# Self attention keys in a ring of three units, loads a unit ahead, and the first cross unit's chunks spread over two units by a table

### What does this kernel compute?

```python
x = _L0_xattn_ref(x, ctx_768, ...)            # first layer: 8 heads of 256 over 1601 keys; before the part that is changed
x = cross_attn(layernorm(x, ln1_g, ln1_b), layernorm(x, ln1_g, ln1_b), q1_w, k1_w, v1_w, o1_w, o1_b) + x   # self: 512 keys
x = cross_attn(layernorm(x, ln2_g, ln2_b), context, q2_w, k2_w, v2_w, o2_w, o2_b) + x                      # cross: 1601 keys
x = geglu_ff(layernorm(x, ln3_g, ln3_b), ff1_w, ff1_b, ff2_w, ff2_b) + x

def cross_attn(x, ctx, qw, kw, vw, ow, ob):    # x [4, 512, 256], H = 16 heads of DH = 16
    q, k, v = heads(linear(x, qw)), heads(linear(ctx, kw)), heads(linear(ctx, vw))   # [b, 16, n, 16]
    sim = einsum('bihd,bjhd->bhij', q, k) * DH ** -0.5
    return linear(einsum('bhij,bjhd->bihd', softmax(sim), v), ow, ob)
```

### Which lines change?

Keys of self attention had one ring of ten slots together with those of cross attention, each slot as wide as a cross head (1664 columns). Now self attention has a ring of twelve slots of 512 columns (three units) behind the first six wide slots, with semaphores of its own. Queries and all self keys of unit u + 2 are issued at the first tile of unit u, ahead of the other work of that tile; before, keys of heads 2 and 3 of unit u + 1 were issued at the first tile, and keys of heads 0 and 1 and queries of unit u + 2 at the third. A load of a unit waits for the stack stores of its own half of the heads alone, and for that the order of the splits is q0, k0, q1, k1. Keys of the first cross unit, and of two heads of the next, are issued in unit 12. The chunks follow a table over key tiles: those of units 13, 14 and 15 are spread over the eight tiles of units 12 and 13, and those of unit 16 over seven tiles of units 14 and 15, where they had three tiles of unit 15. All other units keep their places. Query slots stay three.

```diff
-SLOT0 = [CH0[u] + u for u in range(NU + 1)]
-def chunk_goal(u, k):
-    n = chunks_of(u + 1)
-    return min(n, -(-n * (k + 1) // (tiles_of(u) - 1)))
+CHUNKS_AT = [[] for _ in range(GRP0[NU])]
+def issue_chunks(units, first, last):
+    items = [(u, n) for u in units for n in range(chunks_of(u))]
+    sent = 0
+    for now in range(first, last + 1):
+        goal = -(-len(items) * (now - first + 1) // (last - first + 1))
+        CHUNKS_AT[now] += items[sent:goal]
+        sent = goal
+for u in range(1, NU):
+    if u not in (NS - 3, NS - 2, NS - 1, NS):
+        issue_chunks([u], GRP0[u - 1], GRP0[u] - 2)
+issue_chunks([NS - 3, NS - 2, NS - 1], GRP0[NS - 4], GRP0[NS - 2] - 1)
+issue_chunks([NS], GRP0[NS - 2], GRP0[NS] - 2)
+ROWS_AT = {GRP0[u] - 1: u for u in range(1, NU)}
...
+KSLOTS, SELF_UNITS = 10, 3
+SELF_SLOTS = SELF_UNITS * G
+SELF_KEYS = 6 * NKP
...
-EARLY = {"a.t0": 0, "a.t1": 2, "a.q0": 4, "a.q1": 5, "a.k0": 6, "a.k1": 7, "a.v0": 9, "a.v1": 10}
+EARLY = {"a.t0": 0, "a.t1": 2, "a.q0": 4, "a.k0": 5, "a.q1": 6, "a.k1": 7, "a.v0": 9, "a.v1": 10}
...
-        def key_slot(u, i):
-            return (G * u + i) % KSLOTS
+        def keys(u, i, rows, k0, kn):
+            if is_cross(u):
+                at = (G * (u - NS) + i) % KSLOTS * NKP
+            else:
+                at = SELF_KEYS + (G * u + i) % SELF_SLOTS * NQ
+            return ks[0:rows, span(at + k0, kn)]
...
             def load_queries(u):
-                stacks_stored(batch_of(u), ("b.x0", "b.x1") if is_cross(u) else ("a.q0", "a.q1"))
+                half = u % NG * 2 // NG
+                stacks_stored(batch_of(u), [f"b.x{half}" if is_cross(u) else f"a.q{half}"])
...
-                    stacks_stored(batch_of(u), ("a.k0", "a.k1"))
+                    stacks_stored(batch_of(u), [f"a.k{u % NG * 2 // NG}"])
...
                     if k == 0 and u >= 1:
                         sp.wait_ge(s["qk1_done"], G * GRP0[u])
-                        load_key_heads(u + 1, range(2, G))
-                    if k == 2 and u >= 1:
-                        load_key_heads(u + 2, range(2))
                         load_queries(u + 2)
+                        if not is_cross(u + 2):
+                            load_key_heads(u + 2, range(G))
+                        if is_cross(u):
+                            load_key_heads(u + 1, range(2, G))
+                            load_key_heads(u + 2, range(2))
+                    if k == 2 and u == NS - 4:
+                        load_key_heads(NS, range(G))
+                        load_key_heads(NS + 1, range(2))
...
# TensorE, unit(u)
-                        for m in range(sent, upto):
-                            chunk(u + 1, m)
+                        for v, m in chunks[sent:upto]:
+                            chunk(v, m)
...
-                    if following and k == nk - 1:
-                        max_rows1(u + 1)
+                    if now in ROWS_AT:
+                        max_rows1(ROWS_AT[now])
...
# VectorE
             def chunk_maximum1(u, n):
+                if n == 0 and u and not is_cross(u):
+                    dve.wait_ge(s["m1_ready"], u)
...
             def unit(u):
+                for now in range(GRP0[u], GRP0[u + 1]):
+                    if now == GRP0[NS - 2]:
+                        maxima1(NS - 1)
+                    for v, n in CHUNKS_AT[now]:
+                        chunk_maximum1(v, n)
+                        if n == chunks_of(v) - 1 and v != NS - 1:
+                            maxima1(v)
+                    side(now)
```

More of the change, by code:

```diff
@@ L73 @@
 CH0 = [sum(chunks_of(v) for v in range(u)) for u in range(NU + 1)]
-SLOT0 = [CH0[u] + u for u in range(NU + 1)]
-def chunk_goal(u, k):
-    n = chunks_of(u + 1)
-    return min(n, -(-n * (k + 1) // (tiles_of(u) - 1)))
+CHUNKS_AT = [[] for _ in range(GRP0[NU])]
[12 more added lines that the diff above has]
+ROWS_AT = {GRP0[u] - 1: u for u in range(1, NU)}
+SEQUENCE = [("chunk", 0, n) for n in range(chunks_of(0))] + [("rows", 0, 0)]
+for now in range(GRP0[NU]):
+    SEQUENCE += [("chunk", u, n) for u, n in CHUNKS_AT[now]]
+    if now in ROWS_AT:
+        SEQUENCE.append(("rows", ROWS_AT[now], 0))
+SLOT = {item: n for n, item in enumerate(SEQUENCE)}
 SCORE_BANKS, VALUE_BANK, CHUNK_BANKS, SIDE_BANK = (0, 1, 2), 3, (4, 5, 6), 7
 SCORE_DEPTH, CHUNK_DEPTH = len(SCORE_BANKS), len(CHUNK_BANKS)
-KSLOTS, QSLOTS = 10, 3
+QSLOTS = 3
+KSLOTS, SELF_UNITS = 10, 3
+SELF_SLOTS = SELF_UNITS * G
+SELF_KEYS = 6 * NKP
+assert SELF_KEYS + SELF_SLOTS * NQ <= KSLOTS * NKP
 BEFORE, BEHIND = -100, 10 ** 6
 SELF_AT = {1: -12, 2: 2, 3: 14}
-EARLY = {"a.t0": 0, "a.t1": 2, "a.q0": 4, "a.q1": 5, "a.k0": 6, "a.k1": 7, "a.v0": 9, "a.v1": 10}
+EARLY = {"a.t0": 0, "a.t1": 2, "a.q0": 4, "a.k0": 5, "a.q1": 6, "a.k1": 7, "a.v0": 9, "a.v1": 10}
 CROSS_AT = {0: 28, 1: 43, 2: 60, 3: 76}
@@ L96 @@
     p = SELF_AT.get(b)
-    for name, d in (("a.t0", 9), ("a.t1", 11), ("a.q0", 13), ("a.q1", 15), ("a.k0", 17), ("a.k1", 19),
+    for name, d in (("a.t0", 9), ("a.t1", 11), ("a.q0", 13), ("a.k0", 15), ("a.q1", 17), ("a.k1", 19),
                     ("a.v0", 20), ("a.v1", 21)):
@@ L112 @@
     PLACE[key] = BEHIND + n
-BEFORE_BANKS = {"a.t0": 0, "a.t1": 1, "a.q0": 2, "a.q1": 3, "a.k0": 4, "a.k1": 5, "a.v0": 6, "a.v1": 7}
+BEFORE_BANKS = {"a.t0": 0, "a.t1": 1, "a.q0": 2, "a.k0": 3, "a.q1": 4, "a.k1": 5, "a.v0": 6, "a.v1": 7}
 BEHIND_BANKS = {(LATE, "c.y0"): 7, (LATE, "c.y1"): 6, (NB - 1, "c.o0"): 4, (NB - 1, "c.o1"): 5, (NB - 1, "c.t0"): 2,
@@ L244, in program @@
         at[0] = phase_at
-        ks = place("ks", [P, KSLOTS, NKP], BF16)
+        ks = place("ks", [P, KSLOTS * NKP], BF16)
         qs = place("qs", [P, QSLOTS, G, NQ], BF16)
@@ L285, in program @@
         side_free = [sem(f"side_free{i}") for i in range(8)]
-        ks_loaded = [sem(f"ks_loaded{i}") for i in range(KSLOTS)]
+        ks_loaded = [sem(f"ks_loaded{i}") for i in range(SELF_SLOTS)]
+        kx_loaded = [sem(f"kx_loaded{i}") for i in range(KSLOTS)]
         st_stored = [sem(f"st_stored{i}") for i in range(STG)]
@@ L321, in prime, with keys_loaded @@
                 eng.sem_inc(s[n], 16 if n.endswith("_stored") else 1)
-        def key_slot(u, i):
-            return (G * u + i) % KSLOTS
-        def key_uses(u, i):
-            return (G * u + i) // KSLOTS + 1
+        def keys(u, i, rows, k0, kn):
[4 more added lines that the diff above has]
+            return ks[0:rows, span(at + k0, kn)]
+        def keys_loaded(u, i):
+            if is_cross(u):
+                n = G * (u - NS) + i
+                return kx_loaded[n % KSLOTS], n // KSLOTS + 1
+            n = G * u + i
+            return ks_loaded[n % SELF_SLOTS], n // SELF_SLOTS + 1
         def wait_side_free(eng, key):
@@ L517, in load_key_heads @@
                 if not is_cross(u):
-                    stacks_stored(batch_of(u), ("a.k0", "a.k1"))
+                    stacks_stored(batch_of(u), [f"a.k{u % NG * 2 // NG}"])
                 src, n = ((stack_kx, NKP) if is_cross(u) else (stack_k, NQ))
                 for i in heads:
-                    sp.dma_start(ks[0:112, key_slot(u, i), 0:n], src[batch_of(u), u % NG, i].rearrange("r d n -> (r d) n")) \
-                      .then_inc(ks_loaded[key_slot(u, i)], 16)
+                    sp.dma_start(keys(u, i, 112, 0, n), src[batch_of(u), u % NG, i].rearrange("r d n -> (r d) n")) \
+                      .then_inc(keys_loaded(u, i)[0], 16)
             def load_values(u):
@@ L528, in load_values @@
                   .then_inc(s["vc_loaded"], 16)
-            for n in range(4):
+            for n in range(2):
                 store_stack(SPLITS[n])
[L532 to L535, removed]
+            for u in range(2):
+                load_queries(u)
+                load_key_heads(u, range(G))
+            for n in range(2, 4):
+                store_stack(SPLITS[n])
             load_queries(2)
-            load_key_heads(2, range(2))
+            load_key_heads(2, range(G))
             for i, (_, w) in enumerate(ff1):
@@ L1059, in wait_chunk_bank @@
             def wait_chunk_bank(slot):
-                before = slot - CHUNK_DEPTH
-                if before < 0:
+                if slot < CHUNK_DEPTH:
                     return
-                u = max(v for v in range(NU) if SLOT0[v] <= before)
-                if before - SLOT0[u] == chunks_of(u):
+                kind, u, n = SEQUENCE[slot - CHUNK_DEPTH]
+                if kind == "rows":
                     pe.wait_ge(s["m1_rows"], 2 * u + 2)
                 else:
-                    pe.wait_ge(s["c_free"], CH0[u] + before - SLOT0[u] + 1)
+                    pe.wait_ge(s["c_free"], CH0[u] + n + 1)
             def chunk(u, n):
@@ L1077, in chunk @@
                 if n % per == 0:
-                    pe.wait_ge(ks_loaded[key_slot(u, i)], 16 * key_uses(u, i))
-                slot = SLOT0[u] + n
+                    loaded, uses = keys_loaded(u, i)
+                    pe.wait_ge(loaded, 16 * uses)
```

(53 more changed lines are left out.)

### What did one profiled run look like?

One profiled execution on the slowest core, in us unless ns is written; L12 is line 12 of the kernel. 1 busy time (PEld: TensorE's weight loads), 2 busy tenths in 40 slices (PEclk: granted clock), 3 DMA queues, 4 the chain that ended last, 5 costly groups with the idle time before them and its releaser, 6 DMA issues.

```text
span 2953.7 us, 36204 instructions
## 1 busy us (share of the span) xinstructions
PE 2633.2 (89%) x12092; PEld 1611.8 (55%) x12092; DVE 2106.9 (71%) x3834; ACT 1294.8 (44%) x2304; POOL 316.7 (11%) x184
## 2 busy tenths in 40 slices
PE   3699998999989999899997477878899989999988
PEld 3576876788768877687775222322322324334326
DVE  3788877888778887688874767656787766666733
ACT  0133333333333333333332256553667565665671
POOL 2695002000020000200000000000100000000000
PEclk7899999999999999999999688987999999999999
DMA  8000303001030010200003323313413122122201
GB/s 261 9 13 7 140 11 115 8 4 41 11 115 4 7 40 11 100 19 7 4 1 128 125 79 94 93 58 89 100 53 79 32 63 55 43 53 55 48 1 30
DMA packets 127752, 162.93 MB, mean 55 GB/s; under 512 B 40024, under 2 KB 101212, under 8 KB 126304
## 3 DMA queue, kind: packets, MB, share of 16 engines
q1 hardware_dynamic: 127104, 160.64, 18.8%
q0 software_dynamic: 512, 0.53, 0.1%
HBM read 104.51 MB, written 60.56 MB: 56 GB/s over the span
## 4 chain that ended last, share of the span: by engine, by line
PE 72%; DVE 17%; issue 3%; DMA 3%; ACT 3%; SPq 2%; POOL 0%; DVEq 0%; ACTq 0%; POOLq 0%
PE ps L1107 8%; PE ps L1081 7%; PE ps L1123 6%; DVE nmp L1680 4%; PE ps L884 3%; DVE nm L1680 3%; PE ps L869 3%; PE ps L873 3%; PE ps L885 3%; PE ps L871 3%; PE ps L886 3%; PE ps L870 3%; PE ps L872 3%; PE ps L838 3%; PE ps L888 3%
## 5 line engine op out<-in xcount | busy, mean ns | idle before, releaser
L1316 ACT ACTIVATE pe<-ps 128x512 f32<-128x512 f32 x1088 | 586.0, 600 | 353.0 <-PE ps L1123 348.9
L1680 DVE TENSOR_REDUCE nmp<-ps 128x1 f32<-128x401 f32 x1024 | 511.4, 567 | 231.5 <-PE ps L1081 230.8
L1183 ACT ACTIVATE pt<-ps 128x512 f32<-128x512 f32 x416 | 248.6, 598 | 877.6 <-PE ps L873 822.0
L1081 PE MATMUL ps<-ks,qs 96*128 96x401 bf16 (+1 forms) x1280 | 430.2, 367 | 107.9 <-DMA ks<-stack_k 39.3
L1123 PE MATMUL ps<-qs,ks 104*128 104x512 bf16 x1088 | 414.6, 394 | 41.0 <-ACT pe L1316 38.9
L1475 DVE TENSOR_TENSOR acc<-acc,pt 128x512 f32<-128x512 f32 x384 | 273.9, 713 | 210.4 <-ACT ph L1184 203.6
L1081 PEld LDWEIGHTS ps<-ks,qs 96*128 96x128 bf16 x1280 | 126.5, 99 | 399.4 <-DVE nmp L1680 205.7
L1477 DVE TENSOR_TENSOR pl<-pt,ph 128x512 fp32r<-128x512 f32 x416 | 295.4, 710 | 0.0
L1417 DVE TENSOR_REDUCE nmp<-ps 128x1 f32<-128x402 f32 x512 | 271.9, 569 | 28.1 <-PE ps L814 27.4
L1123 PEld LDWEIGHTS ps<-qs,ks 104*128 104x128 bf16 x1088 | 104.5, 99 | 269.1 <-ACT pe L1316 172.7
L1184 ACT ACTIVATE ph<-ps 128x512 fp32r<-128x512 f32 x416 | 246.8, 593 | 0.0
(11 more groups left out here) (224 smaller groups left out, 4054.5 us busy)
## 6 DMA issues: line engine op xcount, KB each, us to landing
ks<-stack_kx SPq DMA_DIRECT2D x64, 364.0 KB, 5.2
stack_kx<-stk SPq DMA_DIRECT2D x48, 416.0 KB
abuf<-scr_a SPq DMA_DIRECT2D x32, 256.0 KB, 2.7
rB<-rden_d SPq DMA_DIRECT2D x32, 256.0 KB, 4.6
ks<-stack_k SPq DMA_DIRECT2D x64, 112.0 KB, 3.7
vc<-values_x SPq DMA_DIRECT2D x16, 416.0 KB, 6.3
stack_q<-stg SPq DMA_DIRECT2D x48, 128.0 KB
stack_k<-stg SPq DMA_DIRECT2D x48, 128.0 KB
```

What stands on the lines that cost most here:

```text
L1081: pe.matmul(bank(CHUNK_BANKS[slot % CHUNK_DEPTH], kn), qs[0:MROW, u % QSLOTS, i, span(P * q, P)], ks[0:MROW, key_slot(u, i), span(k0, kn)] ...
L1316: sc.activation(pe1[:, n % 8, :], ps[:, SCORE_BANKS[n % SCORE_DEPTH], :], ACT.Exp) \
L1680: dve.tensor_reduce(dst, ps[:, o, 0:m], AX.X, ALU.max, negate=True).then_inc(s["c_free"], 1)
```

### How fast was the old version?

| | |
|---|---|
| median of three runs | 2953.22 us (2949.3 to 2962.76) |
| the profiled execution | 2955.43 us, span 2953.7 us |
| PE busy | 2633.2 us (89%) |
| DVE busy | 2106.9 us (71%) |
| ACT busy | 1294.8 us (44%) |
| POOL busy | 316.7 us (11%) |
| mean granted TensorE clock | 0.944 |
| self units | about 1683 to 2063 us of the span |

### What was expected?

No engine was taken as full in self attention; waits for loads and unit 15's dense chunks cost the time. Removed waits 22, clock 5 and levelling 10 sum to 37 us: 2916 us, range 2901 to 2934 us.

### What happened to the run time?

Faster: a run takes 1.6% less time than it did.

The new kernel took 2905.38 us in the median of four runs (2904.19 to 2915.1) against 2953.39 us before, a ratio of 0.9843 with a 95% interval of 0.9824 to 0.9863: 1.6% faster. Timed once more on another chip it took 2913.15 us against 2951.67 us (0.9871, 0.9856 to 0.9887). The profiled executions, whose spans are 2953.7 and 2902.5 us, differ by 51.2 us.

What follows compares the result with a forecast made beforehand.

Steps and rivals of the forecast that it cites:

- That waits for loads lie on the path: Self attention units: TensorE's 31.8 us of waits for keys and queries are on the path; loads come late, behind stores.
- That 9 us of waits would stay: Units 15 and 16: query slots come free one tile or none before their first chunk; about 9 us of waits kept.
- The removal of waits: Self attention units: loads issued at a unit's first tile with three units of keys remove about 22 us of waits.
- The clock after waits: Self attention units after a wait: the clock is low; such units together give some 5 us more.
- one disturbed unit: The unit at 1727 us: takes 29 us at a clock of 0.77 and loses 3.0 us against 0.91.
- The levelling of unit 16's 64 chunks: Units 12 to 15: levelling the first cross unit's chunks, all in unit 15, gives 10 us beyond waits already counted.
- its share of 0.82 for VectorE: Units 12 to 15: at the undisturbed unit's VectorE share, 14.82/18 = 0.82, their work needs 86 us, not 97.
- That the cross units keep their time: Cross units behind the self units: they keep their chunks' places and their time, so no gain or loss.
- That late query slots, or maxima that VectorE takes in order, could stall all engines and turn the sign: Units 15 and 16: stalls undo both gains and add waits, 2970 us; slower by over 0.5% had chance 0.02.

Runs made afterwards that it cites:

- second pair: The new kernel unchanged, and the new kernel with the old places of the chunks, timed again on one chip: 2913.15 us and 2918.10 us.
- nothing pulled ahead: New kernel with chunks of units 13 and 14 at their old places, those of 15 and 16 over seven tiles of units 14 and 15: 2912.31 us.

### Why was the prediction right, and which of its terms were off?

The main cause of the gain is that TensorE no longer waits for loads of queries and keys in the self attention units. It had stood 31.8 us for them and then ran at a low clock; units 0 to 11 (27.9 us of these waits), where the chunks keep their places, went from 282.0 to 249.8 us, 32.2 of the 51.2 us between the profiled spans. The forecast was 2916 us, between 2901 and 2934 us; measured were 2905.38 us.

**That waits for loads lie on the path, since the loads are issued late and behind stores: right.** With the ring of three units alone, and loads still issued at a unit's third key tile, units 0 to 11 took 262.0 us: the waits for keys had gone, 8.5 us of waits for queries remained. Issued at the first tile, 249.6 us. With the old ring, the new order of the stores and loads that wait for their own half alone, 278.9 us: the waits stood as they were and the kernel's time was unchanged (ratio 0.9993, 0.9981 to 1.0006). Room for a third unit lets every load be issued a unit ahead. That it was needed is not shown: the two long waits before (8.05 and 8.95 us of 17.8 us for keys) were for loads that stood in the queue behind a store whose data were not ready, and no run put these loads ahead of that store in the old ring; nor did one issue the queries, whose slots stayed three, at the first tile there. The Trainium skill, page "DMA: Bandwidth & Descriptors", section "Rules for kernel authors", has the rule to issue a DMA early, compute, and wait late; the trace agrees, as the store of 3.63 us still stands ahead of some loads and costs nothing now.

**That 9 us of waits would stay, as the query slots of units 15 and 16 come free at the last moment: wrong.** TensorE has no wait for a load left, and in the whole of units 12 to 15 there had been only 3.9 us before. The slots do come free late, but the loads still landed in time. The queries of unit 16 were issued at 1967.19 us, and the first chunk came at 1971.28 us: in between TensorE had the maxima's rows, sixteen value matmuls and a projection to do, in program order ahead of the chunk.

```profile
1967.19 0.32 SPq L546 DMA_DIRECT2D qs<-stack_x  x1
1967.74 0.22 PE L1131 MATMUL ps<-identb,m 128*8 128x128 bf16 x1 [0.21 <-DVE nm L1721]
...
1967.97 1.02 PE L1149 MATMUL ps<-pe,vself 128*32 128x512 f32 x5
1968.92 0.50 PE L1035 MATMUL ps<-xhi,wq 128*128 128x512 f32 x1
...
1970.05 1.06 PE L1149 MATMUL ps<-pe,vself 128*32 128x512 f32 x8
...
1971.28 0.68 PE L1122 MATMUL ps<-ks,qs 96*128 96x401 bf16 x3
```

**The removal of waits, forecast at 22 us: about right, for two errors that cancel.** All 27.9 us of units 0 to 11 (17.8 for keys, 10.1 for queries) went, more than the 22 us, but TensorE's idle time there fell by 21.1 us only. It now waits longer for VectorE's maxima, 20.9 against 14.2 us in these units: part of a removed wait is taken over by the next limit, which the forecast left out. In units 12 to 15, with the chunks at their old places, idle time fell by 0.6 us (13.5 to 12.9).

**The clock after waits, forecast at 5 us: too small.** TensorE's busy time for the same matmuls of units 0 to 11 fell by 11.1 us, the mean granted clock rose from 0.88 to 0.94 of 2.4 GHz. With the chunks at their old places, units 12 to 15 add 2.7 us (91.59 to 88.86), 13.8 us in all. This is the term that was mis-sized most. The forecast worked 3.0 us out of one disturbed unit and guessed the rest. The same working on the whole stage, 217.46 us busy at 0.88 against the 0.91 of an undisturbed unit, gives 7.2 us, nearer but still too little, as the clock rose above 0.91. Before a wait of 8.05 us a score matmul took 0.41 us and behind it 0.63 us; the chunk that ended the wait took 0.61 us, where others take 0.38. That is the low level of 1.2 GHz. The Trainium skill, page "TensorE: Matmul & The Clock Gate", section "HAM oscillation — how this bites in real kernels", tells of this, a kernel whose waits for DMA return it to the low level each time. The trace agrees for this wait.

**The levelling of unit 16's 64 chunks, forecast at 10 us: right in size.** With all else new and only the chunks at their old places, units 12 to 15 took 101.8 us against 91.8, and 101.7 against 91.7 in a second pair. By the medians of whole times the step is 17.5 us in one pair and 5.0 us in the other. A wait for a load is not the reason: with none, unit 15 still took 48.5 us, in which VectorE was busy 33.4. There VectorE set the pace of 22 chunks for 10.8 us, and then stood 4.6 us while TensorE did a projection of 5.2 us. The low clock has a part in it, 0.75 in that unit: the same projection takes 3.6 us at full clock. How the 10 us divide between turns and clock no run shows. Spread over two units and with earlier chunks pulled ahead, chunks run beside exponentials and values; unit 15 took 24.1 us at a full clock, while units 12 and 13 grew from 34.8 to 42.0 us. The forecast's windows for these four units added up to 97 us and missed their ends (105.1 us from cut to cut); its share of 0.82 for VectorE came near the 78.09/91.78 = 0.85 measured.

**That the cross units keep their time: right as far as it shows.** They took 775.2 us against 778.9, but the kernel before with only the order of the stores and the halves changed took 775.6 us; so the 3.7 us are nothing that the ring or the places of the chunks gave. The self units also began 4.5 us earlier, of which 3.7 us lie ahead of any changed work: VectorE's last low part of the first norm begins at 1635.02 against 1638.72 us, and in a second profile of the new kernel at 1639.78 us. So of 51.2 us, 45.5 us are in the self units, where 37 us were forecast. The other 5.7 us stand in no term of the forecast, and no run shows a cause in the change for them; on a second chip the whole gain was 38.5 us.

**That late query slots, or maxima that VectorE takes in order, could stall all engines and turn the sign (2970 us): did not occur.** One pair of VectorE's instructions for the maxima of unit 15 took 3.4 us longer, and TensorE stood 1.08 us behind it; the last section shows it.

### What carries over to other kernels?

Where a prefetch ring holds less than the unit in use, the next and the one after, part of every load is issued in the unit that needs it. A wait for a load can be paid twice, as idle time and as a low clock behind it: 21 and 11 us here. In a queue that issues in order, look at what stands ahead of a load and what that waits for, before making the ring larger. Judge a load by the work that stands in program order between its issue and its first use, and not by tiles. Work for one engine that another engine paces should be spread to where both have other work; packed together, the two took turns here and each stood in the other's time.

### What did the runs show of the hardware that was not expected?

VectorE's busy time in units 12 to 15 was 78.09 us in the new kernel and 74.84 us with the old places of the chunks, for the same 159 instructions. The new table puts the maxima of unit 15 where GpSimd multiplies the outputs. The timeline of the new kernel:

```profile
1967.32 4.54 POOL L786 TENSOR_TENSOR on<-on,rB 128x2048 f32<-128x2048 f32 x1 [25.92 <-DMA rB<-rden_d]
1968.92 2.98 DVE L1731 CAST m<-nm 128x16 bf16<-128x16 f32 x1
1971.80 0.88 POOL L775 COPY vg<-vc 128x832 f32<-128x832 f32 x1
1971.93 0.78 DVE L1732 TENSOR_TENSOR m<-nm,m 128x16 bf16<-128x16 f32 x1
1972.63 4.90 DVE L1721 TENSOR_REDUCE nmp<-ps 128x1 f32<-128x401 f32 x10
1973.25 1.31 PE L1122 MATMUL ps<-ks,qs 96*128 96x401 bf16 x3 [1.08 <-DVE nmp L1721]
```

A cast of sixteen elements a partition, 0.18 us in the median, took 2.98 us and ended with GpSimd's multiply; the subtraction behind it took 0.78 us and ended 0.03 us after GpSimd's copy: 2.80 and 0.60 us more than the usual 0.18. The first reduction for unit 16 came behind them, and TensorE stood 1.08 us for it. In the second profile of the new kernel the cast took 2.98 us again, and in the kernel before and in those with the old places of the chunks, or with nothing pulled ahead, no such cast or subtraction took over 0.19 us. The Trainium skill, page "SBUF — State Buffer", section "SBUF: two separate sides", says that the two engines share a pair of ports by an exclusive lock held for a whole instruction. The trace agrees with that for this cast; no run here moved it alone.
